# Gate and up products in the turned layout, with the gate's factor applied on GpSimd

## The chip, the cores and the metric

The kernel runs on one core of a Trainium2 chip. The metric is the device time of one execution in microseconds (us); lower is better. The core has four engines that compute, each with its own queue that it works through in order: TensorE (PE in the profile; PEld are its weight loads), VectorE (DVE), ScalarE (ACT) and GpSimd (POOL). SyncE (SP) issues the DMAs. The engines meet only at semaphores.

## The reference

The input `x` is 64 blocks of 64 channels and 512 times, float32. Two layers follow, each a conditioned product and a feed-forward network with quantized activations and ternary weights, added to the input:

```
h0 = cond0(x)                            # 64x64 matrix per block, chosen by index, plus a bias
x  = x + bitlinear(layer_norm(gelu(silu(bitlinear(h0, w1) + b1))), w2) + b2
h1 = cond1(x)                            # 64x64 matrix per block, chosen by index
gate = bitlinear(h1, w_gate)             # act_quant(h1) @ ternary(w_gate).T, 512 -> 2048
up   = bitlinear(h1, w_up)               # 512 -> 2048
x  = x + bitlinear(fwht(silu(gate) * up), w_down)     # Walsh-Hadamard over 2048, then 2048 -> 512
```

`act_quant` scales each row (token) by 127 or 128 over its largest magnitude, rounds, and divides again. `weight_quant` rounds to -1, 0, 1 with the mean magnitude as scale. So the product of rounded integers has to be multiplied by one factor per token and one per weight matrix: for the gate this factor, called `dg`, stands ahead of the silu and can't be left out; for `up` it is put off to the next quantization.

## The kernel before, in words

Two blocks make a tile of 128 rows (tokens) by 512; there are 32 tiles. Each goes through some 30 steps on the four engines, and in every pass of the loop each engine takes the steps of six or seven different tiles, at different stages (`silu_gate(u, i - 7, 0)` is step `silu_gate`, tile i-7, quarter 0). The first 12 passes are written out, with the preparation of the weights between them; then a loop runs two tiles per turn; `finish` holds the last tiles. The order of each engine's queue is written out in `step` and `finish`, one for each engine. The eight PSUM banks are shared by the table `BANKS`, which names the users of a bank in turn with their stage; `bank_free` makes PE wait until the user before was read.

The weights are loaded, their mean magnitude is taken (`MAGNITUDES`, on ACT or DVE), they are rounded (`ROUNDINGS`, on ACT or DVE), clipped and turned on PE, and stay in SBUF as bf16 with the contracted index on the partitions.

The second layer, to which the change belongs, goes like this for a tile:
- `cond1` (PE), `keep_x1` (ACT), `amax_x1` (DVE), `chain_x1` (POOL, five operations on one column: inverse, scale, and the factors `dg` and `cu`), `round_x1` (ACT), `turn_x1` (PE, four transposes), `take_x1` (DVE).
- `gate` and `up2` (PE, line 1949): for each quarter of 512 outputs four products, with the turned tile as weights and 512 columns of `gate_t` or `up_t` moving. The result has the tokens on the partitions.
- `silu_gate` (ACT, L996) reads a gate quarter from PSUM and applies silu with `dg` as scale, one number per partition. `gate_up` (DVE, L1472) multiplies by the up quarter in place.
- `turn_inter` (PE, f32 transposes through L1937) turns the quarter, `take_inter` (ACT, L1005) copies it from PSUM, `had128` (PE, L2002) multiplies by a 128x128 Hadamard matrix, which gives the tokens back to the partitions.
- The other factor 16 of the Walsh-Hadamard transform is four butterfly stages on DVE: `butterfly1` from PSUM (with `keep_low` on ACT), `butterfly2` to `butterfly4` between the SBUF tiles `fly0` and `fly1` (L1394, L1395, each a sum and a difference over 1024 elements). `amax_y` (L1502) takes the largest magnitude.
- `chain_out` (POOL), `round_y` (ACT, L1032), `turn_y` (PE), `take_y` (ACT, L1015), `down` (PE), `residual2` (DVE, L1514), `store_y` (SP).

The first layer of other tiles runs in between: `keep_x0`, `square_x0`, `round_x0`, `take_x0`, `silu_h`, `gelu_h`, `square_h`, `square_v`, `round_h`, `take_h` on ACT; `amax_x0`, `scale_up1`, `centre`, `norm`, `amax_v`, `residual1` on DVE; `chain_x0`, `mean_h`, `rstd_h`, `chain_h`, `residual_bias` on POOL; `cond0`, `turn_x0`, `up1`, `turn_h`, `second` on PE. `square_h` waits for `mean_h`, `centre` for `square_h`, `cond1` for `residual1`.

## Time and profile before

| | |
|---|---|
| median of 3 runs | 1028.33 us (1025.44 to 1028.79) |
| profiled execution | 1026.7 us, span 1024.9 us |
| busy: PE, DVE, ACT, POOL | 928.1, 922.2, 925.3, 433.2 us |
| mean granted clock of TensorE | 0.975 of full speed |
| HBM | 43.39 MB read, 8.39 MB written, 51 GB/s |

The span runs from the first to the last instruction. A row of the timeline gives start, duration, engine, line, operation, result and inputs, and how long the engine was idle ahead of it and for whom. Operations in one queue overlap: the next one starts some 0.1 us before the last is counted as ended (on PE 0.2 to 0.3 us), so the distance from start to start is what an operation costs its engine.

### The profile page before, as it was taken

To read this page: it belongs to the slowest core of one execution; us is meant where nothing else is said; L and a number is where in the kernel's file an instruction comes from. 1 tells how busy PE (TensorE), PEld (TensorE's weight loads), DVE (VectorE), ACT (ScalarE), POOL (GpSimd) and SP (SyncE) were. 2 spreads that over 40 slices of the span, in tenths; PEclk is the share of its full clock that TensorE was granted. 3 is DMA by queue.
4 is the path that set the end of the run, shared out by engine and by line. 5 is a ranking of instruction groups with operands and counts; after the bars stand their busy time and mean duration, and the time that the engine had idled before them with its cause. 6 is when DMAs were issued, how large, how long until landed. Compare 5 with 4: busy or idle time off the path is not lost. (4 is left out here: it accounts for less than half of the span.)

```text
span 1024.9 us, 19523 instructions
## 1 busy us (share of the span) xinstructions
PE 928.1 (91%) x5840; PEld 553.9 (54%) x5939; DVE 922.2 (90%) x968; ACT 925.3 (90%) x1071; POOL 433.2 (42%) x814
## 2 busy tenths in 40 slices
PE   1557699999999999999999999999999999999897
PEld 0434455555555555555555555555555555555564
DVE  2988789999999999999999999999999999999975
...
DMA packets 32495, 52.33 MB, mean 51 GB/s; under 512 B 12228, under 2 KB 12484, under 8 KB 31044
## 3 DMA queue, kind: packets, MB, share of 16 engines
...
q14 instruction: 20, 0.16, 0.1%
HBM read 43.39 MB, written 8.39 MB: 51 GB/s over the span
## 5 line engine op out<-in xcount | busy, mean ns | idle before, releaser
L1949 PE MATMUL pB<-gate_up_t,xq_t 128*128 128x512 bf16 x993 | 235.2, 379 | 2.3 <-ACT arena L1005 0.5
L1949 PEld LDWEIGHTS pB<-gate_up_t,xq_t 128*128 128x128 bf16 x1024 | 98.7, 98 | 114.2 <-ACT arena L1005 0.9
L1949 PE MATMUL pB<-w_t,xq_t 128*128 128x512 bf16 x505 | 132.5, 385 | 17.6 <-ACT arena L996 10.9
L1937 PE MATMUL pB<-ident,arena 128*128 128x128 f16 (+1 forms) x1520 | 131.9, 238 | 5.0 <-DVE arena L1521 1.5
L2002 PE MATMUL pB<-had,arena 128*128 128x128 f32 x1024 | 133.4, 278 | 1.2 <-ACT arena L1005 0.7
L1937 PEld LDWEIGHTS pB<-ident,arena 128*128 128x128 f16 (+1 forms) x1520 | 120.0, 113 | 25.3 <-DVE arena L1472 2.6
L2002 PEld LDWEIGHTS pB<-had,arena 128*128 128x128 f32 x1024 | 125.1, 192 | 14.7 <-ACT arena L996 5.0
L2020 PE MATMUL pB<-down_t,arena 128*128 128x512 bf16 x480 | 124.7, 383 | 3.0 <-DVE arena L1528 0.8
L2020 PE MATMUL pB<-w_t,hq_t 128*128 128x512 bf16 x483 | 120.5, 381 | 4.3 <-ACT hq_t L974 1.4
L1394 DVE TENSOR_TENSOR arena<-arena 128x1024 f32<-128x1024 f32 x96 | 117.4, 1223 | 3.6 <-PE pB L1937 0.8
L1395 DVE TENSOR_TENSOR arena<-arena 128x1024 f32<-128x1024 f32 x96 | 116.8, 1217 | 0.0
L1414 DVE SCALAR_TENSOR_TENSOR arena<-pB,col,b_rows 128x512 f32<-128x512 f32 x124 | 92.0, 742 | 3.2 <-PE pB L1949 3.2
L1949 PEld LDWEIGHTS pB<-w_t,xq_t 128*128 128x128 bf16 x512 | 48.0, 99 | 85.0 <-ACT arena L996 24.3
L996 ACT ACTIVATE arena<-pB,col 128x512 f32<-128x512 f32 x128 | 83.8, 682 | 10.0 <-PE pB L1949 9.6
L1472 DVE TENSOR_TENSOR arena<-arena,pB 128x512 f32<-128x512 f32 x128 | 83.4, 679 | 9.2 <-PE pB L1949 5.6
L574 POOL TENSOR_SCALAR col<-col 128x1 f32<-128x1 f32 x32 | 13.5, 423 | 175.2 <-ACT scratch L928 175.0
L1005 ACT ACTIVATE arena<-pB 128x512 f32<-128x512 f32 x128 | 77.7, 608 | 7.5 <-PE pB L1937 7.4
L2020 PEld LDWEIGHTS pB<-w_t,hq_t 128*128 128x128 bf16 x512 | 46.5, 98 | 66.5 <-ACT hq_t L974 19.3
L967 ACT ACTIVATE arena<-arena,col 128x2048 f32<-128x2048 f32 x31 | 62.1, 2004 | 20.1 <-POOL col L642 20.0
L1434 DVE SCALAR_TENSOR_TENSOR arena<-arena,col,lnb_rows 128x2048 f32<-128x2048 f32 x31 | 72.9, 2352 | 4.2 <-POOL col L617 1.2
L1015 ACT ACTIVATE arena<-pB,powers 128x1024 bf16<-128x1024 f16 x62 | 68.9, 1115 | 8.0 <-PE pB L1937 8.0
L2020 PEld LDWEIGHTS pB<-down_t,arena 128*128 128x128 bf16 x512 | 47.9, 99 | 48.8 <-issue 9.6
...
## 6 DMA issues: line engine op xcount, KB each, us to landing
...
```

Of the source, the lines that this page charges most:

```text
L996: nc.scalar.activation(inter[:, n * D:(n + 1) * D], bank("gate", n)[:, :], ACT.Silu, scale=c("dg", tile % 2)).then_inc(silu1_ready, 1)
L1005: nc.scalar.activation(inter_t[:, 4 * n:4 * n + 4, :].rearrange("p h t -> p (h t)"), bank("inter", n)[:, :], ACT.Copy).then_inc(it_ready[n ...
L1015: nc.scalar.activation(hq1_t[:, 8 * n:8 * n + 8, :].rearrange("p k t -> p (k t)"), bank("y", n)[:, :].bitcast(F16), ACT.Relu, scale=-1.0, ...
L1394: nc.vector.tensor_tensor(s, a, b, ALU.add).then_inc(fly_done, 1)
L1395: nc.vector.tensor_tensor(d, a, b, ALU.subtract).then_inc(fly_done, 1)
L1414: nc.vector.scalar_tensor_tensor(hid_of(u, tile)[:, cols], bank("up1", n)[:, :], c("d0", tile % 2), b1_rows[:, cols], ALU.mult, ALU.add).t ...
L1434: nc.vector.scalar_tensor_tensor(h, h, c("rstd", tile % 2), lnb_rows[:, :], ALU.mult, ALU.add)\
L1472: nc.vector.tensor_tensor(inter[:, cols], inter[:, cols], bank("up2", n)[:, :], ALU.mult)\
L1937: last = nc.tensor.transpose(dst[:, b * P:(b + 1) * P], src[:, (first + b) * P:(first + b + 1) * P], eye[:, :])
L1949: last = nc.tensor.matmul(dst[:, :], x_t[:, k, :], w_t[:, k, n * D:(n + 1) * D], start=(k == 0), stop=(k == KD - 1))
L2002: last = nc.tensor.matmul(bank("had", n)[:, b * P:(b + 1) * P], inter_t[:, 4 * n + b, :], had[:, :], start=(b == 0), stop=(b == 3), skip_g ...
L2020: last = nc.tensor.matmul(dst[:, :], x_t[:, k, :], w_t[:, k, :], start=(k == 0 and starts), stop=(k == KI - 1))
```

## The change

Gate and up are multiplied the other way round: 128 columns of the weights are the stationary operand, the turned tile moves (128 columns), and the result has the outputs on the partitions and the tokens along the row. A quarter is 16 products in place of 4. That is the layout that `had128` needs, so `turn_inter` and `take_inter` go, and `gate_up` writes straight into `inter_t`.

The factor `dg` is now needed along the row. `turn_d` (PE) turns the column of factors, spread over 128 columns, into 128 equal rows; `take_d` (ACT) copies them to SBUF. For each gate quarter `keep_gate` (ACT) copies the product from PSUM, `scale_gate` (POOL) multiplies by the rows of factors, and `silu_gate` (ACT) works in SBUF without a scale.

The last butterfly stage is split: POOL does the first quarter of the columns, DVE the other three (`butterfly4_quarter`, `butterfly4`). `amax_most_of_y` takes the maximum of the three quarters and puts it next to the fourth in memory, and `amax_y` runs over the fourth and that number.

All orders, the bank table and the distribution of the weights' preparation are new: ACT takes 19 of 20 magnitudes (17 before) and 9 of 20 roundings (13). The loop starts at pass 10 in place of 12.

```diff
-    LOOP_FROM, LOOP_TO = 12, TILES
+    LOOP_FROM, LOOP_TO = 10, TILES
...
+        d_rows = sb("d_rows", [P, P])
...
+        most_and_quarter = arena[:, 5 * INNER - 1:5 * INNER + D]
...
+            def butterfly4_quarter(u, tile):
+                pool.wait_ge(fly_done, done(u, tile, 10, 8))
+                v, w = (x[:, 0:D].rearrange("p (a b n) -> p a b n", b=2, n=P) for x in (fly0, fly1))
+                nc.gpsimd.tensor_tensor(w[:, :, 0, :], v[:, :, 0, :], v[:, :, 1, :], ALU.add).then_inc(fly_quarter, 1)
+                nc.gpsimd.tensor_tensor(w[:, :, 1, :], v[:, :, 0, :], v[:, :, 1, :], ALU.subtract).then_inc(fly_quarter, 1)
+
+            def scale_gate(u, tile, n):
+                pool.wait_ge(gate_kept, done(u, tile, 4, n + 1))
+                if n == 0:
+                    pool.wait_ge(d_ready, done(u, tile, 1))
+                part = inter[:, n * D:(n + 1) * D].rearrange("p (h t) -> p h t", h=4)
+                nc.gpsimd.tensor_tensor(part, part, d_rows.rearrange("p (a t) -> p a t", a=1).to_broadcast([P, 4, P]),
+                                        ALU.mult).then_inc(gate_scaled, 1)
...
-            def silu_gate(u, tile, n):
+            def take_d(u, tile):
+                act.wait_ge(d_turned, done(u, tile, 1))
+                if has(u, tile - 1):
+                    act.wait_ge(gate_scaled, done(u, tile - 1, 4))
+                nc.scalar.activation(d_rows[:, :], bank("d")[:, 0:P], ACT.Copy).then_inc(d_ready, 1)
+
+            def keep_gate(u, tile, n):
                 act.wait_ge(gate_done, done(u, tile, 4, n + 1))
-                if n == 0:
-                    act.wait_ge(chain1, done(u, tile, 5, 4))
...
-                    act.wait_ge(it_done, done(u, tile - 1, 4, n + 1))
-                nc.scalar.activation(inter[:, n * D:(n + 1) * D], bank("gate", n)[:, :], ACT.Silu,
-                                     scale=c("dg", tile % 2)).then_inc(silu1_ready, 1)
-
-            def take_inter(u, tile, n):
...
+                    act.wait_ge(inter_ready, done(u, tile - 1, 4, n + 1))
+                nc.scalar.activation(inter[:, n * D:(n + 1) * D], bank("gate", n)[:, :], ACT.Copy).then_inc(gate_kept, 1)
+
+            def silu_gate(u, tile, n):
+                act.wait_ge(gate_scaled, done(u, tile, 4, n + 1))
+                nc.scalar.activation(inter[:, n * D:(n + 1) * D], inter[:, n * D:(n + 1) * D], ACT.Silu)\
+                    .then_inc(silu1_ready, 1)
...
-                nc.vector.tensor_tensor(inter[:, cols], inter[:, cols], bank("up2", n)[:, :], ALU.mult)\
-                    .then_inc(inter_ready, 1)
+                if has(u, tile - 1):
+                    dve.wait_ge(had_done, done(u, tile - 1, 4, n + 1))
+                nc.vector.tensor_tensor(inter_t[:, 4 * n:4 * n + 4, :].rearrange("p h t -> p (h t)"), inter[:, cols],
+                                        bank("up2", n)[:, :], ALU.mult).then_inc(inter_ready, 1)
...
             def butterfly4(u, tile):
-                butterfly(u, tile, 3, fly1, fly0)
+                dve.wait_ge(fly_done, done(u, tile, 10, 8))
+                (a, b), (s, d) = pair(fly0[:, D:], 0), pair(fly1[:, D:], 0)
...
+            def amax_most_of_y(u, tile):
+                dve.wait_ge(fly_done, done(u, tile, 10))
+                nc.vector.tensor_reduce(fly0[:, INNER - 1:INNER], fly1[:, D:], AX.X, ALU.max, apply_absolute_value=True)\
+                    .then_inc(ymost_ready, 1)
...
             def amax_y(u, tile):
+                dve.wait_ge(ymost_ready, done(u, tile, 1))
+                dve.wait_ge(fly_quarter, done(u, tile, 2))
...
+            def product_t(dst, x_t, w_t, n, product_sem):
+                for b in range(4):
+                    at = (4 * n + b) * P
+                    for k in range(KD):
+                        last = nc.tensor.matmul(dst[:, b * P:(b + 1) * P], w_t[:, k, at:at + P], x_t[:, k, :],
+                                                start=(b == 0 and k == 0), stop=(b == 3 and k == KD - 1), skip_group_check=True)
+                last.then_inc(product_sem, 1)
+
+            def turn_d(u, tile):
+                pe.wait_ge(chain1, done(u, tile, 5, 4))
+                bank_free("d", 0, u, tile)
+                nc.tensor.transpose(bank("d")[:, 0:P], c("dg", tile % 2).to_broadcast([P, P]), ident[:, :])\
+                    .then_inc(d_turned, 1)
...
-                product(bank("gate", n), xq1_t, gate_t, n, gate_done)
+                product_t(bank("gate", n), xq1_t, gate_t, n, gate_done)
...
-                product(bank("up2", n), xq1_t, up_t, n, up2_done)
+                product_t(bank("up2", n), xq1_t, up_t, n, up2_done)
```

The new orders are shown at three places, each of them a stretch of the pass that repeats in the loop.

ACT, from `gelu_h` on, before. `L949` is `gelu_h`, `L996` `silu_gate`, `L956` `square_h`, `L922` `keep_x0`, `L1032` `round_y`, `L1005` `take_inter`, `L1015` `take_y`:

```order
L949 ACTIVATE arena,col<-arena 128x2048
L996 ACT_TABLE_LOAD
L996 ACTIVATE arena<-pB,col 128x512
L956 ACTIVATE scratch,col<-arena,col 128x2048
L996 ACTIVATE arena<-pB,col 128x512 x2
L922 ACTIVATE xc<-pB,bias_col 128x512
L1032 ACTIVATE arena<-arena,col 128x2048
L1005 ACTIVATE arena<-pB 128x512
L1015 ACTIVATE arena<-pB,powers 128x1024
```

The same stretch now. `L1008` is `gelu_h`, `L1061` `keep_gate`, `L1052` `take_d`, `L981` `keep_x0`, `L1066` `silu_gate`, `L1015` `square_h`, `L1093` `round_y`:

```order
L1008 ACTIVATE arena,col<-arena 128x2048
L1061 ACTIVATE arena<-pB 128x512
L1052 ACTIVATE d_rows<-pB 128x128
L981 ACTIVATE xc<-pB,bias_col 128x512
L1061 ACTIVATE arena<-pB 128x512
L1066 ACT_TABLE_LOAD
L1066 ACTIVATE arena<-arena 128x512
L1061 ACTIVATE arena<-pB 128x512
L1015 ACTIVATE scratch,col<-arena,col 128x2048
L1066 ACTIVATE arena<-arena 128x512
L1093 ACTIVATE arena<-arena,col 128x2048
```

Three copies, `take_d` and `keep_x0` moved ahead of `square_h`, and each silu stands two or more places behind its copy.

POOL, from the last steps of `chain_x1` to the first of `rstd_h`, before. `L666` and `L673` are steps 2 and 3 of `chain_x1`, `L649` the last of `chain_h`, `L605` `mean_h`, `L690` to `L698` `chain_out`, `L613` `rstd_h`:

```order
L666 TENSOR_SCALAR col<-col 128x1
L673 TENSOR_SCALAR col<-col,wcol 128x1
L649 TENSOR_SCALAR col<-col,wcol 128x1
L605 TENSOR_SCALAR col<-col 128x1
L690 TENSOR_SCALAR col<-col 128x1
L694 TENSOR_TENSOR col<-col,powers 128x1
L698 TENSOR_SCALAR col<-col 128x1
L613 TENSOR_SCALAR col<-col 128x1
```

The same stretch now. `L676`, `L683`, `L690` are steps 2 to 4 of `chain_x1`, `L608` the last of `chain_x0`, `L566` and `L567` the quarter butterflies, `L575` `scale_gate`, `L615` `mean_h`, `L700` to `L708` `chain_out`, `L623` `rstd_h`:

```order
L676 TENSOR_SCALAR col<-col 128x1
L683 TENSOR_SCALAR col<-col,wcol 128x1
L608 TENSOR_SCALAR col<-col,wcol 128x1
L690 TENSOR_SCALAR col<-col,wcol 128x1
L566 TENSOR_TENSOR arena<-arena 128x2x128
L567 TENSOR_TENSOR arena<-arena 128x2x128
L575 TENSOR_TENSOR arena<-arena,d_rows 128x512 x2
L615 TENSOR_SCALAR col<-col 128x1
L700 TENSOR_SCALAR col<-col 128x1
L704 TENSOR_TENSOR col<-col,powers 128x1
L708 TENSOR_SCALAR col<-col 128x1
L575 TENSOR_TENSOR arena<-arena,d_rows 128x512
```

`mean_h` now stands behind two quarter butterflies and two `scale_gate`; the third `scale_gate` is behind `chain_out` and ahead of `rstd_h`.

PE, from the gate's first product to the Hadamard product, before. `L1949` is `up1` (with `w_t`) or gate and up (with `gate_up_t`), `L1937` a transpose, `L2047` and `L2020` `down`, `L2002` `had128`:

```order
L1949 MATMUL pB<-gate_up_t,xq_t 128x512 x24
L1949 MATMUL pB<-w_t,xq_t 128x512 x4
L1949 MATMUL pB<-gate_up_t,xq_t 128x512 x4
L1937 MATMUL pB<-ident,arena 128x128 x28
L1949 MATMUL pB<-gate_up_t,xq_t 128x512 x4
L2047 MATMUL pB<-sum_rows,sum_factors 128x512
L2020 MATMUL pB<-down_t,arena 128x512 x4
L2002 MATMUL pB<-had,arena 128x128 x4
```

The same stretch now. `L2091` is `turn_d`, `L2083` gate and up, `L2053` `up1`, `L2117` `had128`, `L2041` a transpose of `turn_y`:

```order
L2091 MATMUL pB<-ident,col 128x128
L2083 MATMUL pB<-xq_t,gate_up_t 128x128 x64
L2053 MATMUL pB<-w_t,xq_t 128x512 x8
L2083 MATMUL pB<-xq_t,gate_up_t 128x128 x48
L2053 MATMUL pB<-w_t,xq_t 128x512 x4
L2117 MATMUL pB<-had,arena 128x128 x8
L2041 MATMUL pB<-ident,arena 128x128 x8
L2083 MATMUL pB<-xq_t,gate_up_t 128x128 x16
```

The 16 transposes of `turn_inter` are gone (12 of them are in the 28 of before), and two quarters of `had128` come ahead of the last gate quarter, whose 16 products stand between the two halves of `turn_y`.

## Rows read from the trace of the kernel before

**Rows 1.** The page: busy time, share of the span and count of instructions.

```profile
PE 928.1 (91%) x5840; PEld 553.9 (54%) x5939; DVE 922.2 (90%) x968; ACT 925.3 (90%) x1071; POOL 433.2 (42%) x814
```

**Rows 2.** Timeline of ACT, L1032: start, duration, both in us, operation.

```profile
162.03 2.01 ACT L1032 ACTIVATE arena<-arena,col 128x2048 f32<-128x2048 f32 x1
...
893.09 2.01 ACT L1032 ACTIVATE arena<-arena,col 128x2048 f32<-128x2048 f32 x1
```

**Rows 3.** Windows, five tiles: length, busy us by engine, clock, DMA, GB/s.

```profile
410.00:550.00 140.00, 136.68 (x849) 80.12 (x863) 132.43 (x136) 134.69 (x160) 68.87 (x125) 1.00 0.10 30
```

**Rows 4.** Timeline of ACT, a wait and the next operation.

```profile
538.71 2.00 ACT L967 ACTIVATE arena<-arena,col 128x2048 f32<-128x2048 f32 x1 [0.61 <-POOL col L642]
540.71 0.60 ACT L981 ACTIVATE xc<-pB 128x512 f32<-128x512 f32 x1
```

**Rows 5.** Timeline of DVE, parts of one tile.

```profile
515.29 1.23 DVE L1394 TENSOR_TENSOR arena<-arena 128x1024 f32<-128x1024 f32 x1
516.43 1.22 DVE L1395 TENSOR_TENSOR arena<-arena 128x1024 f32<-128x1024 f32 x1
...
527.87 2.35 DVE L1424 SCALAR_TENSOR_TENSOR arena<-arena,col,g_rows 128x2048 f32<-128x2048 f32 x1
530.32 2.35 DVE L1434 SCALAR_TENSOR_TENSOR arena<-arena,col,lnb_rows 128x2048 f32<-128x2048 f32 x1
532.59 0.68 DVE L1399 TENSOR_REDUCE col<-xc 128x1 f32<-128x512 f32 x1
...
533.78 2.28 DVE L1439 TENSOR_REDUCE col<-arena 128x1 f32<-128x2048 f32 x1
535.97 0.74 DVE L1414 SCALAR_TENSOR_TENSOR arena<-pB,col,b_rows 128x512 f32<-128x512 f32 x1
537.84 0.75 DVE L1514 SCALAR_TENSOR_TENSOR arena<-pB,col,x 128x512 f32<-128x512 f32 x1 [1.13 <-issue]
538.73 0.75 DVE L1452 SCALAR_TENSOR_TENSOR x<-pB,col,xb 128x512 f32<-128x512 f32 x1
```

**Rows 6.** Timeline of PE: products, transposes, counts at the end.

```profile
507.47 1.03 PE L2020 MATMUL pB<-down_t,arena 128*128 128x512 bf16 x4
508.34 0.60 PE L1937 MATMUL pB<-ident,arena 128*128 128x128 f32 x4
508.77 1.03 PE L2020 MATMUL pB<-down_t,arena 128*128 128x512 bf16 x4
...
512.69 1.11 PE L2002 MATMUL pB<-had,arena 128*128 128x128 f32 x8
513.64 1.06 PE L1937 MATMUL pB<-ident,arena 128*128 128x128 f16 x16
514.53 1.08 PE L1931 MATMUL pB<-x,cw 128*128 128x512 f32 x2
```

**Rows 7.** Groups of ACT by line and form: busy us, mean ns, idle before.

```profile
L996 ACT ACTIVATE arena<-pB,col 128x512 f32<-128x512 f32 x128 | 83.8, 682 | 10.0 <-PE pB L1949 9.6
...
L1005 ACT ACTIVATE arena<-pB 128x512 f32<-128x512 f32 x128 | 77.7, 608 | 7.5 <-PE pB L1937 7.4
...
L928 ACT ACTIVATE scratch<-xc 128x512 bf16<-128x512 f32 x32 | 19.9, 623 | 0.1
...
L899 ACT ACTIVATE low_half<-arena 128x2048 bf16<-128x2048 f32 x9 | 17.1, 1903 | 1.1 <-DMA arena<-in_L_ffn_w_up_dram 0.7
```

**Rows 8.** Timeline of POOL: `residual_bias`, and three one-column operations beside butterflies.

```profile
511.04 1.28 POOL L565 TENSOR_TENSOR xb<-xb,b_rows 128x512 f32<-128x512 f32 x1
...
515.35 1.22 POOL L666 TENSOR_SCALAR col<-col 128x1 f32<-128x1 f32 x1
516.54 1.25 POOL L673 TENSOR_SCALAR col<-col,wcol 128x1 f32<-128x1 f32 x1
517.75 2.34 POOL L649 TENSOR_SCALAR col<-col,wcol 128x1 f32<-128x1 f32 x1
```

**Rows 9.** Line L649 of POOL: count, duration ns minimum, median, maximum.

```profile
L649 POOL TENSOR_SCALAR col<-col,wcol x32: 267/2341/2342, 90.9 to 960.6; 128x1 f32<-128x1 f32 x32
```

More of the change, by code:

```diff
@@ L1035, in step @@
             def step(u, i):
+                if has(u, i - 4):
+                    round_x0(u, i - 4)
+                if first(u, i - 2):
+                    round_weight(W2, 0)
+                if has(u, i - 6):
+                    take_h(u, i - 6, 0)
+                if has(u, i - 4):
+                    take_x0(u, i - 4)
+                if has(u, i - 6):
+                    take_h(u, i - 6, 1)
+                if has(u, i - 7):
+                    round_x1(u, i - 7)
+                if first(u, i - 3):
+                    round_weight(GATE, 0)
@@ new lines, in step @@
+                if has(u, i - 5):
+                    gelu_h(u, i - 5)
+                if has(u, i - 7):
+                    keep_gate(u, i - 7, 0)
+                    take_d(u, i - 7)
+                if first(u, i - 3):
+                    round_weight(GATE, 1)
+                if first(u, i - 1):
+                    magnitude(W2, 1)
+                if has(u, i - 3):
+                    keep_x0(u, i - 3)
+                if has(u, i - 7):
+                    keep_gate(u, i - 7, 1)
+                    silu_gate(u, i - 7, 0)
+                    keep_gate(u, i - 7, 2)
@@ new lines, in step @@
+                if first(u, i - 1):
+                    magnitude(W2, 2)
+                if first(u, i - 3):
+                    magnitude(UP, 0)
+                if has(u, i - 7):
+                    silu_gate(u, i - 7, 2)
+                if first(u, i - 2):
+                    magnitude(GATE, 1)
+                    magnitude(GATE, 0)
+                if has(u, i - 8):
+                    take_y(u, i - 8, 1)
+                if has(u, i - 7):
+                    keep_gate(u, i - 7, 3)
@@ L1148, in finish @@
+                take_h(0, 26, 0)
+                take_x0(0, 28)
+                take_h(0, 26, 1)
                 round_x1(0, 25)
                 gelu_h(0, 27)
+                take_d(0, 25)
+                keep_gate(0, 25, 0)
+                keep_x0(0, 29)
+                keep_gate(0, 25, 1)
                 silu_gate(0, 25, 0)
+                keep_gate(0, 25, 2)
+                square_h(0, 27)
                 silu_gate(0, 25, 1)
-                square_h(0, 27)
+                square_x0(0, 29)
@@ L1190, in finish @@
-                keep_low(0, 26, 0)
-                keep_low(0, 26, 1)
-                take_inter(0, 26, 3)
+                silu_gate(0, 26, 3)
+                silu_h(0, 29)
+                keep_x1(0, 27)
+                round_h(0, 28)
                 round_x0(0, 30)
-                round_h(0, 28)
-                keep_x1(0, 27)
+                take_h(0, 28, 0)
                 take_x0(0, 30)
-                silu_h(0, 29)
-                take_h(0, 28, 0)
                 keep_x0(0, 31)
+                round_x1(0, 27)
@@ L1247, in finish @@
                 round_x1(0, 29)
-                take_h(0, 30, 1)
                 gelu_h(0, 31)
+                keep_gate(0, 29, 0)
+                take_d(0, 29)
+                keep_gate(0, 29, 1)
                 silu_gate(0, 29, 0)
+                keep_gate(0, 29, 2)
+                square_h(0, 31)
                 silu_gate(0, 29, 1)
+                round_y(0, 28)
+                keep_low(0, 29, 0)
                 silu_gate(0, 29, 2)
-                square_h(0, 31)
-                take_inter(0, 29, 0)
@@ L1638, in step @@
-                if has(u, i - 4):
-                    scale_up1(u, i - 4, 1)
                 if has(u, i - 7):
@@ L2383, in finish @@
-                gate(0, 30, 3)
                 up2(0, 30, 1)
```

1474 lines of the change are left out of this document (734 added, 740 removed), and 41 rows, old and new, of the table LAST_USERS.

## The prediction, made before the changed kernel had run

> **What bounds the kernel now.** I read the page first: PE, ACT and DVE are each busy for 90 to 91% of the span, POOL for 42% [rows 1]. No engine stands out, so the next question is how long one tile takes in the middle. `round_y` (ACT L1032) runs once per tile; its first start is at 162.03 us and the one 26 tiles later at 893.09 us, which is 28.12 us per tile [rows 2]. So 731 us of the span are 26 equal tiles; 162 us lie ahead of them (weights, filling the pipeline) and 132 us behind.
>
> A window of five tiles (410 to 550 us) gives the busy time per tile: PE 136.68/5 = 27.3, ACT 134.69/5 = 26.9, DVE 132.43/5 = 26.5, POOL 68.87/5 = 13.8 us, at the full granted clock, 1.00, which is the level of 2.4 GHz [rows 3]. Of the 28.12 us ACT is therefore idle for about 1.2, and one stop of 0.61 us is the wait of `round_h` (L967) for POOL's L642 [rows 4]. DVE is idle for 1.13 us ahead of `residual2` (L1514) [rows 5]. The three engines are nearly full at once, and the tile ends when a ring of waits over all four closes. A change that relieves one engine is worth little unless the ring gets shorter; no tile can fall below ACT's own work.
>
> **PE.** Gate and up are now 128 products of 128 columns per tile where they were 32 of 512. From one row's start to the next, four 512-wide products take 508.34 - 507.47 = 0.87 us, 0.217 each, so 32 of them 6.9 us [rows 6]. The trace of before has no bf16 product of 128 columns that loads new weights each time; two neighbours bound it. The 16-bit transposes are the same pair, a load of 128x128 and 128 columns: 16 from 513.64 to 514.53, 0.056 us each [rows 6]. The f32 pairs of `had128` take (513.64 - 512.69)/8 = 0.12 us [rows 6]. Between 128 x 0.056 = 7.2 and 128 x 0.12 = 15.4 us I take 7.2, since type, load and columns are those of the first. `turn_inter` goes: 16 f32 transposes at (508.77 - 508.34)/4 = 0.11 us are 1.8 us [rows 6]; `turn_d` adds one, 0.1 us. Sum: 27.3 + 0.3 - 1.8 + 0.1 = 25.9 us, 1.4 less. At the upper end it would be 34.1.
> On the 0.056 us, the Trainium skill speaks against me: "TensorE: Matmul & The Clock Gate", section "Back-to-back issue gap", gives about 81 ns per product of 128 columns in streams where every product has its own weight load. The row of transposes, which have a load each too, shows 56 ns. By the page the 128 products would be 10.4 us and PE 29.1 us (an estimate).
>
> **ACT.** Four `silu_gate` from PSUM (682 ns) and four `take_inter` (608 ns) become four `keep_gate`, a plain copy from PSUM of the form of `take_inter`, four `silu_gate` from SBUF to SBUF, nearest to `square_x0` (623 ns), and `take_d`, 128 columns, between nothing and 0.6, taken as 0.2 [rows 7]. 4 x (0.608 + 0.623) + 0.2 against 4 x (0.682 + 0.608): 5.12 against 5.16. ACT's work does not change, 26.9 us, and there are still two table loads per tile, for gelu and for silu.
>
> **DVE.** `butterfly4` keeps three quarters: two operations of 768 where 1024 elements follow each other after 1.14 us [rows 5], about 0.87 each, 0.5 less. `amax_y` splits into 1536 and 513 elements; 2048 took 2.19 (533.78 to 535.97) and the two operations of 512 from 532.59 to 533.78 took 0.6 us each [rows 5], so 1.65 + 0.6 = 2.25, 0.06 more. DVE: 26.1 us.
>
> **POOL.** Four `scale_gate` of 128x512 with two SBUF inputs are the form of `residual_bias`, 1.28 us [rows 8]: 5.1 us. The two quarter butterflies are half as wide, 0.64 each; bounds are 0.27 (a one-column operation) and 1.28. POOL's 13.8 us contain waits: L666, L673 and L649 take 1.22, 1.25 and 2.34 us [rows 8], where L649 alone has a minimum of 0.267 [rows 9]; the first two end at 516.57 and 517.79, just behind the DVE butterflies that ended at 516.52 and 517.65 [rows 5, 8]. So POOL stands still while DVE reads two tensors from SBUF. That is 4.0 us of the 13.8. The new total is 13.8 + 5.1 + 1.3 = 20.2 us of 28, not full, but it is now in the path of every gate quarter, and the two quarter butterflies are released at the same moment as DVE's `butterfly4`, which reads two SBUF tensors.
> "SBUF — State Buffer", section "SBUF: two separate sides" (the Trainium skill), states that such operations take the shared ports as an exclusive lock, and that whichever starts first blocks the other, DVE too. The rows show POOL blocked; DVE blocked by POOL is shown by no row here. By the rule a quarter that starts first delays DVE, not POOL.
>
> **The ring after the change**, walked along the new queues. Between `silu_gate` 1 and the next `keep_x1`, ACT's queue holds three operations of 2048 columns (1.90 [rows 7] less the 0.1 by which each laps the next, so 1.8 to 1.9), two of 1024 (about 1.0, between 512 and 2048) and six of 512 (0.5): 10.7 us. The rest of its 26.9 us, from `keep_x1` over `round_h`, `round_x0`, `take_h`, `take_x0`, `round_x1`, gelu, `keep_gate` 0 to 2 and `silu_gate` 0 to `square_h` and `silu_gate` 1, is 16.2; 0.3 less if the small hand-overs that count as busy do not return: 15.9. From `silu_gate` 1 the way to the next `keep_x1` goes over DVE: `gate_up` 0.6, `centre` 2.3, `scale_up1` 0.66 (0.74 less 0.08), `norm` 2.27, `gate_up` 0.6, `amax_v` 2.19, `residual2` 0.75 [rows 5], then from `residual1` over `cond1` to `keep_x1`, which took from 538.73 to 540.71, 2.0 us [rows 4, 5], and 0.15 for hand-overs: 11.5. The ring: 27.4 to 27.7 us. The work that ACT has queued meanwhile, 10.7, ends 0.8 before that, so `keep_x1` will wait.
> Beside it lies a way over POOL. `butterfly2` starts about when `round_x0` does. From there: four butterflies 4.7, `take_x1` 0.35, `butterfly4` 1.75, then, if POOL waits for `butterfly4` as L649 waited for its neighbours, the last step of `chain_x1` 0.3, two quarters 1.3, two `scale_gate` 2.6, `mean_h` with its hand-over 0.5, and `square_h`: 11.5 us. On ACT the same stretch is 10.9. Then the ring is 0.6 longer, up to 28.3; if POOL gets in between, nothing is added. Of 27.4 to 28.3 I take 27.7: 26 x 0.42 = 11 us gained.
>
> **Ends.** Ahead of the loop ACT takes two magnitudes more (1.90 us, L899) and four roundings less (2.0, a scaled copy of 2048 columns like L967) [rows 4, 7], and DVE the opposite: ACT 4.2 us less, DVE no more than 1. ACT is the busier one there, so 3 us less, between 8 less and 5 more, since the loads stand in another order. At the end the last tile's quarter passes copy, POOL, silu, product where it passed silu, product, turn, copy (about 3.4 against 2.6 us), while PE has 1.4 us less per tile in the last three tiles, where ACT waits for it: 1 us less, between 4 less and 3 more.
> Sum on the profiled execution: 1026.7 - 11 - 3 - 1 = 1011.7 us. The median of the runs shown is 1.6 us above that execution; so 1013.
>
> **Rivals.**
> - Slower: POOL's queue becomes the ring. If a quarter butterfly costs as much as `residual_bias`, 1.28 us [rows 8], the way over POOL grows by 1.3 to 12.8, the tile to 29.3, and the time to 1026.7 + 26 x 1.2 - 4 = 1054; with half of that, 28.65 per tile, 1037. It decides from 11.6 us on that way, where the tile is as long as before. For it: L649 lost two DVE operations in a row. Against: the four `scale_gate` stand where DVE works from PSUM or reduces, and `residual_bias` in such a place took 1.28 us without a wait.
> - PE: the 128-wide products do not run at the pace of transposes. From 0.074 us on (9.5 us for the 128) PE has more to do than 28.12 us. Midway between the two rows, at 0.088 us, PE has 30.0 us: 1026.7 - 4 + 26 x 1.9 = 1072; at the f32 pace 34.1 us and 1178. For it: the sums go four times into the same columns of PSUM, which no transpose does. Against: the row of transposes.
> By the rule of the page on TensorE the tile would take PE's 29.1 us and the kernel 1026.7 - 4 + 26 x 1.0 = 1049 (an estimate).
> - No difference: each stop that goes is replaced by another of its length (`keep_x1` waits for DVE where `round_h` waited for POOL), 28.1 per tile; only the ends remain, 1023 to 1030.
> - A large gain: the waits all fall within queues' slack, and ACT's 26.9 us set the tile: 1026.7 - 26 x 1.2 - 4 = 991.
>
> **Chances.** Forecast (27.3 to 27.9 per tile, 1003 to 1022) 0.46; large gain 0.12; no difference 0.16; POOL 0.18; PE 0.08. About 0.3%, 3 us, is what a measurement tells from no change. Faster: 0.46 + 0.12 and a small part of the case of no difference, 0.60; same 0.13; slower 0.27. The range leaves out the far ends of both sides: 996 to 1043; the forecast's own is 1003 to 1022.
>
> **What would show it.** Right: the 16 products of a gate quarter span about 1.1 us; `round_y` repeats every 27.4 to 28.0 us; ACT's `keep_x1` or `square_h` has the longest wait, `round_h` none; the quarter butterflies take over 1 us because they begin beside `butterfly4`, or `butterfly4` starts late. Wrong: PE products spaced by 0.08 us or more, with ACT and DVE waiting for gate and up; `square_h` waiting over 1 us for `mean_h`, with POOL nearly without idle time; or DVE's two-input operations lengthened beside `scale_gate`.

## The result, and the profile after

| | before | after |
|---|---|---|
| median (6 runs each, on one chip) | 1027.22 us | 1023.64 us |
| range | 1025.44 to 1028.79 | 1022.93 to 1025.69 |
| profiled execution, span | 1026.7, 1024.9 us | 1025.69, 1023.8 us |

The ratio is 0.9969 with a 95% interval of 0.9955 to 0.9983: the change makes the kernel 0.31% faster. The prediction was 1013 us; the gain is 3.6 us where 14 to 15 were forecast. The profiled execution of after is the slowest of its six.

The first line of the page of after has each engine's busy time, to be held against [rows 1]:

```profile
PE 891.8 (87%) x8405; PEld 636.6 (62%) x8531; DVE 936.7 (91%) x1002; ACT 916.5 (90%) x1103; POOL 728.1 (71%) x1006
```

The same window of 140 us as [rows 3] (columns: window, length, busy us and count of PE, PEld, DVE, ACT, POOL, granted clock, DMA share, GB/s):

```profile
410.00:550.00 140.00, 131.75 (x1262) 93.70 (x1280) 136.02 (x141) 134.88 (x167) 114.91 (x157) 1.00 0.10 30
```

By the five tiles of [rows 3], PE has 26.35 us per tile (27.3 before), DVE 27.2 (26.5), ACT 27.0 (26.9), POOL 23.0 (13.8). The timeline of ACT has `round_y` (L1093 now), which answers to [rows 2]: tiles 0, 1, 3, 23 and 26, and the last.

```profile
161.72 1.99 ACT L1093 ACTIVATE arena<-arena,col 128x2048 f32<-128x2048 f32 x1
191.82 1.99 ACT L1093 ACTIVATE arena<-arena,col 128x2048 f32<-128x2048 f32 x1
...
247.67 1.99 ACT L1093 ACTIVATE arena<-arena,col 128x2048 f32<-128x2048 f32 x1
...
805.07 1.99 ACT L1093 ACTIVATE arena<-arena,col 128x2048 f32<-128x2048 f32 x1
...
889.74 2.00 ACT L1093 ACTIVATE arena<-arena,col 128x2048 f32<-128x2048 f32 x1 [0.56 <-POOL col L708]
...
1013.48 1.15 ACT L1093 ACTIVATE arena<-arena,col 128x1024 f32<-128x1024 f32 x1 [13.43 <-POOL col L708]
```

From tile 3 to tile 23 a tile takes (805.07 - 247.67)/20 = 27.87 us; the same 20 tiles of before take 28.125. That distance is called "the tile" below, for every kernel. So 0.25 us per tile are gained. But tile 0 to tile 1 takes 30.10 us (28.09 before), which eats eight tiles' gain, and the last three of the 26 take 84.7 us, 0.2 more than before. Over all 26 tiles 728.0 us are left of 731.1. Ahead of tile 0 after is 0.3 us shorter (161.72 against 162.03), behind tile 26 it is 2.3 longer (1023.8 - 889.74 = 134.1 against 131.8). 0.3 + 3.0 - 2.3 = 1.0, the difference of the two profiled executions.

PE's timeline over one tile, with the waits in brackets:

```profile
512.74 0.62 PE L2041 MATMUL pB<-ident,arena 128*128 128x128 f16 x8 [0.83 <-ACT arena L1026]
...
514.79 0.81 PE L2135 MATMUL pB<-w_t,hq_t 128*128 128x512 bf16 x3 [0.52 <-ACT hq_t L1033]
...
518.36 3.74 PE L2083 MATMUL pB<-xq_t,gate_up_t 128*128 128x128 bf16 x64
522.14 1.67 PE L2053 MATMUL pB<-w_t,xq_t 128*128 128x512 bf16 x7
...
534.65 1.03 PE L2135 MATMUL pB<-w_t,hq_t 128*128 128x512 bf16 x4
535.70 1.16 PE L2117 MATMUL pB<-had,arena 128*128 128x128 f32 x8
536.86 1.10 PE L2070 MATMUL pB<-x,cw 128*128 128x512 f32 x2
...
540.54 0.62 PE L2041 MATMUL pB<-ident,arena 128*128 128x128 f16 x8 [0.83 <-ACT arena L1026]
```

The 64 products take (522.14 - 518.36)/64 = 0.059 us each. From `turn_h` 0 at 512.74 to `cond1` at 536.86 PE stops only for the 0.52 and for 0.16 us; then it waits 0.83 us for `round_h` (L1026), and `turn_h` 0 comes again 27.80 us after the first. Now ACT and DVE in the same tile; L1040 is `keep_x1`, L1026 `round_h`, L1518 `residual1`, L1542 `gate_up`, here quarter 1:

```profile
482.26 0.60 ACT L1040 ACTIVATE xc<-pB 128x512 f32<-128x512 f32 x1 [0.54 <-PE pB L2070]
482.75 1.99 ACT L1026 ACTIVATE arena<-arena,col 128x2048 f32<-128x2048 f32 x1
...
498.65 0.69 DVE L1542 TENSOR_TENSOR arena<-arena,pB 128x512 f32<-128x512 f32 x1 [0.35 <-ACT arena L1066]
...
508.17 0.75 DVE L1518 SCALAR_TENSOR_TENSOR x<-pB,col,xb 128x512 f32<-128x512 f32 x1 [0.20 <-DVE arena L1599]
...
510.20 0.60 ACT L1040 ACTIVATE xc<-pB 128x512 f32<-128x512 f32 x1 [0.55 <-PE pB L2070]
```

That is the ring that the prediction walked: 16.39 us on ACT up to `gate_up` 1, 11.55 over DVE and `cond1` back to `keep_x1`, 27.94 in this tile. Seen from ACT and DVE it closes. Seen from PE, PE's own queue closes as well.

Last, the two engines at the last butterfly stage (DVE L1575 and L1576 are `butterfly4`, POOL L566 and L567 the quarters):

```profile
517.75 0.72 POOL L566 TENSOR_TENSOR arena<-arena 128x256 f32<-128x256 f32 x1
...
517.93 1.36 DVE L1575 TENSOR_TENSOR arena<-arena 128x768 f32<-128x768 f32 x1
...
518.43 1.45 POOL L567 TENSOR_TENSOR arena<-arena 128x256 f32<-128x256 f32 x1
...
519.21 1.49 DVE L1576 TENSOR_TENSOR arena<-arena 128x768 f32<-128x768 f32 x1
520.62 0.74 DVE L1480 SCALAR_TENSOR_TENSOR arena<-pB,col,b_rows 128x512 f32<-128x512 f32 x1
```

DVE needs 2.69 us from the first start to the next operation, not 1.74. In the tail there is one tile whose quarters POOL had done by 985.2 us; there the same two operations took 0.95 us each:

```profile
986.58 0.95 DVE L1575 TENSOR_TENSOR arena<-arena 128x768 f32<-128x768 f32 x1
987.44 0.95 DVE L1576 TENSOR_TENSOR arena<-arena 128x768 f32<-128x768 f32 x1
```

So the two engines take turns, and DVE is held up by POOL: semaphores are not the only place where these two meet.

### The profile page after: what moved, and what is told of

Its sections match the earlier page's. It is cut to its first block and busy times, and to the rows that moved or that the text cites. A ratio compares the mean times of both kernels' runs of the same rounds, so it can differ in the third digit from the quotient of the medians.

```text
span 1023.8 us, 25109 instructions
## 1 busy us (share of the span) xinstructions
PE 891.8 (87%) x8405; PEld 636.6 (62%) x8531; DVE 936.7 (91%) x1002; ACT 916.5 (90%) x1103; POOL 728.1 (71%) x1006
## 5 line engine op out<-in xcount | busy, mean ns | idle before, releaser
L2083 PE MATMUL pB<-xq_t,gate_up_t 128*128 128x128 bf16 x4096 | 245.9, 219 | 1.4 <-DVE xq_t L1530 1.4
L2083 PEld LDWEIGHTS pB<-xq_t,gate_up_t 128*128 128x128 bf16 x4096 | 236.1, 98 | 13.4 <-DVE xq_t L1530 2.2
L575 POOL TENSOR_TENSOR arena<-arena,d_rows 128x512 f32<-128x512 f32 x128 | 166.2, 1308 | 61.2 <-ACT arena L1061 36.6
L2117 PEld LDWEIGHTS pB<-had,arena 128*128 128x128 f32 x1024 | 126.6, 191 | 37.4 <-DVE arena L1542 13.2
L2117 PE MATMUL pB<-had,arena 128*128 128x128 f32 x1024 | 134.0, 278 | 4.0 <-DVE arena L1542 2.3
L2135 PE MATMUL pB<-w_t,hq_t 128*128 128x512 bf16 x478 | 124.6, 382 | 12.9 <-ACT hq_t L1033 10.0
L2053 PE MATMUL pB<-w_t,xq_t 128*128 128x512 bf16 x452 | 115.3, 383 | 7.9 <-DVE arena L1480 2.2
L2135 PE MATMUL pB<-down_t,arena 128*128 128x512 bf16 x480 | 111.5, 383 | 5.3 <-issue 5.3
L2041 PE MATMUL pB<-ident,arena 128*128 128x128 f16 x1008 | 77.5, 221 | 34.7 <-ACT arena L1026 27.4
L1542 DVE TENSOR_TENSOR arena<-arena,pB 128x512 f32<-128x512 f32 x128 | 87.1, 681 | 16.4 <-ACT arena L1066 16.3
L2041 PEld LDWEIGHTS pB<-ident,arena 128*128 128x128 f16 x1008 | 61.5, 99 | 62.8 <-ACT arena L1026 51.7
L2135 PEld LDWEIGHTS pB<-down_t,arena 128*128 128x128 bf16 x512 | 47.8, 99 | 61.1 <-issue 9.8
L1066 ACT ACTIVATE arena<-arena 128x512 f32<-128x512 f32 x128 | 80.0, 625 | 4.6 <-POOL arena L575 4.1
L1061 ACT ACTIVATE arena<-pB 128x512 f32<-128x512 f32 x128 | 75.3, 590 | 8.7 <-PE pB L2083 8.4
L2135 PEld LDWEIGHTS pB<-w_t,hq_t 128*128 128x128 bf16 x512 | 46.5, 98 | 57.1 <-ACT hq_t L1033 8.6
L1460 DVE TENSOR_TENSOR arena<-arena 128x1024 f32<-128x1024 f32 x64 | 78.6, 1228 | 2.9
L2053 PEld LDWEIGHTS pB<-w_t,xq_t 128*128 128x128 bf16 x512 | 47.4, 99 | 51.4 <-DVE arena L1480 2.7
L1461 DVE TENSOR_TENSOR arena<-arena 128x1024 f32<-128x1024 f32 x64 | 77.9, 1217 | 0.0
L1093 ACT ACTIVATE arena<-arena,col 128x2048 f32<-128x2048 f32 (+1 forms) x32 | 62.9, 1965 | 16.2 <-POOL col L708 16.2
```

Source lines behind the costliest of these rows:

```text
L575: nc.gpsimd.tensor_tensor(part, part, d_rows.rearrange("p (a t) -> p a t", a=1).to_broadcast([P, 4, P]), ALU.mult).then_inc(gate_scaled, 1)
L1061: nc.scalar.activation(inter[:, n * D:(n + 1) * D], bank("gate", n)[:, :], ACT.Copy).then_inc(gate_kept, 1)
L1066: nc.scalar.activation(inter[:, n * D:(n + 1) * D], inter[:, n * D:(n + 1) * D], ACT.Silu)\
L1460: nc.vector.tensor_tensor(s, a, b, ALU.add).then_inc(fly_done, 1)
L1461: nc.vector.tensor_tensor(d, a, b, ALU.subtract).then_inc(fly_done, 1)
L1542: nc.vector.tensor_tensor(inter_t[:, 4 * n:4 * n + 4, :].rearrange("p h t -> p (h t)"), inter[:, cols], bank("up2", n)[:, :], ALU.mult).th ...
```

## The experiments

The first theory was the ring of the prediction: ACT and DVE close it, PE's relief lies beside it. Its rival was that the blocking at the butterflies sets the tile. All kernels were timed in 5 rounds beside before; the ratio is to before, with its 95% interval. e4, e5, e9, e10 and e12 leave out a part of the computation, to see how much time hangs on it; the others compute everything.

| kernel | median us | ratio | tile us |
|---|---|---|---|
| after | 1023.64 | 0.9969 (0.9955 to 0.9983) | 27.87 |
| e1 quarters back on DVE | 1024.25 | 0.9970 (0.9959 to 0.9982) | 27.87 |
| e2 gate_up 2 late | 1051.41 | 1.0235 (1.0219 to 1.0251) | 28.95 |
| e3 PE + 0.87 | 1045.00 | 1.0175 (1.0158 to 1.0192) | 28.70 |
| e4 ACT's copies short | 1025.93 | 0.9980 (0.9968 to 0.9991) | 27.84 |
| e5 PE - 0.65 | 1024.57 | 0.9979 (0.9969 to 0.9988) | 27.83 |
| e6 before, PE + 0.87 | 1051.23 | 1.0243 (1.0227 to 1.0260) | 28.98 |
| e7 round_h first | 1050.39 | 1.0234 (1.0219 to 1.0249) | 28.75 |
| e8 round_h and amax_v first | 1052.18 | 1.0251 (1.0235 to 1.0266) | 28.81 |
| e9 e4 and e5 together | 1018.72 | 0.9912 (0.9896 to 0.9928) | 27.53 |
| e10 before, PE - 0.65 | 1017.10 | 0.9899 (0.9884 to 0.9915) | 27.80 |
| e11 the end changed | 1022.58 | 0.9953 (0.9940 to 0.9966) | 27.87 |
| e12 e9 and e1 together | 1013.29 | 0.9865 (0.9847 to 0.9883) | 27.22 |

**e1: is it the blocking at the butterflies?**

```diff
-                (a, b), (s, d) = pair(fly0[:, D:], 0), pair(fly1[:, D:], 0)
+                (a, b), (s, d) = pair(fly0, 0), pair(fly1, 0)
...
-                nc.gpsimd.tensor_tensor(w[:, :, 0, :], v[:, :, 0, :], v[:, :, 1, :], ALU.add).then_inc(fly_quarter, 1)
-                nc.gpsimd.tensor_tensor(w[:, :, 1, :], v[:, :, 0, :], v[:, :, 1, :], ALU.subtract).then_inc(fly_quarter, 1)
+                pool.sem_inc(fly_quarter, 2)
```

> The kernel after, but the two quarter butterflies of POOL are given back to DVE (butterfly4 whole, 1024 columns per operation). Ring theory: butterfly4 lies ahead of the point where DVE waits 0.26 to 0.35 us for silu_gate 1, and the ring does not pass it, so the time stays within 3 us of the kernel after (1021 to 1027), although the two DVE operations shrink from 2.6 us (490.06 to 492.67) to about 2.3. Contention theory (the two engines' blocking of each other sets the tile): the 0.33 us per tile come back, 26 x 0.33 = 9 us, 1015 or less.

The tile stays at 27.87. The window shows what came free, 0.4 us per tile on DVE and 4.5 on POOL:

```profile
410.00:550.00 140.00, 131.78 (x1266) 93.83 (x1284) 134.11 (x142) 134.91 (x166) 92.41 (x147) 1.00 0.10 30
```

The whole `butterfly4` takes 2.27 us from its first start to the next operation, less than three quarters of it beside POOL (2.69); L1574 and L1575 are `butterfly4` here:

```profile
514.61 1.22 DVE L1574 TENSOR_TENSOR arena<-arena 128x1024 f32<-128x1024 f32 x1
515.74 1.22 DVE L1575 TENSOR_TENSOR arena<-arena 128x1024 f32<-128x1024 f32 x1
516.88 0.74 DVE L1479 SCALAR_TENSOR_TENSOR arena<-pB,col,b_rows 128x512 f32<-128x512 f32 x1
```

The blocking is real and does not set the tile of after.

**e2: shorten the ring on DVE.** In the queues of `step`:

```diff
 DVE: norm(i-5)
-     gate_up(i-7, 2)
      amax_v(i-5), residual2(i-8), residual1(i-6)
+     gate_up(i-7, 2)
 PE:  second(i-6, 3)
-     had128(i-7, 2), cond1(i-6), had128(i-7, 3)
+     cond1(i-6), had128(i-7, 2), had128(i-7, 3)
```

> The kernel after, with two orders changed: on DVE gate_up 2 stands behind residual1 and no longer between norm and amax_v; on PE cond1 stands ahead of had128 2. No work is added or removed. Ring theory: 0.6 us leave the way from silu_gate 1 to keep_x1, whose wait of 0.55 us goes; the tile falls from 27.94 to about 27.4 and the time by 10 to 14 us, to 1010 to 1014. Contention theory, or PE as the bound: nothing is gained, 1021 to 1027.

Both theories missed: 1.08 us per tile more. Its timeline on DVE and PE:

```profile
520.78 0.75 DVE L1599 SCALAR_TENSOR_TENSOR arena<-pB,col,x 128x512 f32<-128x512 f32 x1 [0.25 <-PE pB L2135]
521.83 0.75 DVE L1518 SCALAR_TENSOR_TENSOR x<-pB,col,xb 128x512 f32<-128x512 f32 x1 [0.30 <-PE pB L2135]
...
522.73 1.10 PE L2070 MATMUL pB<-x,cw 128*128 128x512 f32 x2 [1.18 <-DVE x L1518]
...
524.81 0.69 DVE L1556 TENSOR_TENSOR arena<-low_half,pB 128x512 f32<-128x512 f32 x1 [1.04 <-issue]
```

DVE reached `residual2` and `residual1` early only to wait for `down` 3 and `second` 3 (L2135): PE was no earlier. PE then stood 1.18 us at `cond1`, with `had128` 2 now behind it, and DVE's `butterfly1` stood 1.04.

**e3: load PE.** `up1` 3 is computed twice:

```diff
+                if n == 3:
+                    for k in range(KD):
+                        nc.tensor.matmul(bank("up1", n)[:, :], xq0_t[:, k, :], w1_t[:, k, n * D:(n + 1) * D],
+                                         start=(k == 0), stop=(k == KD - 1))
                 product(bank("up1", n), xq0_t, w1_t, n, up1_done)
```

> The kernel after, but PE computes the last quarter of up1 twice (four products of 512 columns more per tile, 0.87 us; the output is unchanged). Ring theory: PE's 26.35 us per tile become 27.2, under the 27.94 that the ring takes, and up1 3 is not on it: 1021 to 1028. PE theory (PE's work still sets the tile, its waits being small): 26 x 0.87 = 22 us more, 1046.

The tile grows by 28.70 - 27.87 = 0.83 of the 0.87 us. The ring as the only limit falls: PE has no slack, though its busy share fell to 87%. PE's waits belong to a chain that begins and ends on PE: `turn_h`, PE's queue down to `cond1` (`residual1` on DVE runs beside `had128` 2), `keep_x1` and `round_h` (ACT), `turn_h`.

**e4: shorten the ring on ACT.**

```diff
-                nc.scalar.activation(inter[:, n * D:(n + 1) * D], bank("gate", n)[:, :], ACT.Copy).then_inc(gate_kept, 1)
+                w = D if first(u, tile) or n == 3 else P
+                nc.scalar.activation(inter[:, n * D:n * D + w], bank("gate", n)[:, 0:w], ACT.Copy).then_inc(gate_kept, 1)
```

> The kernel after, but keep_gate 0 to 2 copy only 128 of their 512 columns (from the second tile on; the rest of the gate is left out of the computation). Ring theory: these three copies stand between keep_x1 and square_h on ACT; each falls from 0.48 us to about 0.16, so the ring is 0.96 shorter, 27.0; DVE's 27.2 us of work then takes over, 27.2 to 27.5 per tile: 1005 to 1013. Contention theory: ACT's work is not what the tile waits for, 1021 to 1027.

Nothing is gained (27.84). The waits of DVE in one tile (495 to 523 us; columns: who, for whom, us in total, times, longest) are down to one, at `residual1` for PE's `second`:

```profile
DVE x L1519 <- PE pB L2136: 0.3, 1, 0.3
```

In after its longer wait was the 0.35 us at `gate_up` 1, for ACT; that one is gone. With ACT's part shorter, PE's chain holds the tile at the same length.

**e5: relieve PE.** `up1` 3 is one product of four:

```diff
-                product(bank("up1", n), xq0_t, w1_t, n, up1_done)
+                if n < 3:
+                    product(bank("up1", n), xq0_t, w1_t, n, up1_done)
+                else:
+                    nc.tensor.matmul(bank("up1", n)[:, :], xq0_t[:, 0, :], w1_t[:, 0, n * D:(n + 1) * D], start=True,
+                                     stop=True).then_inc(up1_done, 1)
```

> The kernel after, but the last quarter of up1 is one product instead of four (three quarters of that sum are left out of the computation): 0.65 us less on PE per tile, at the place where e3 added 0.87. e3 added 21 us, 0.8 per tile, so the first ring theory has fallen. PE theory (the tile is PE's queue: its work and the few waits in it): the slope of e3 goes on, 26 x 0.65 = 17 us less, about 1007. Two-ring theory (PE's queue sets the tile, but the ring over ACT and DVE, gate_up 1 to keep_x1, is only 0.1 to 0.2 us shorter): the tile falls to 27.7 or 27.8 and the time by 0 to 6 us, 1018 to 1024.

Nothing is gained either (27.83): adding work to PE costs in full, taking it away brings nothing. The waits in one tile (495 to 523 us) show the other ring closing, `gate_up` 1 for ACT and, new, `cond1` for DVE's `residual1`:

```profile
DVE arena L1542 <- ACT arena L1066: 0.3, 1, 0.3
...
PE pB L2074 <- DVE x L1518: 0.2, 1, 0.2
```

**e6 and e10: the same two edits on before.**

> The kernel BEFORE, with the last quarter of up1 computed twice as in e3 (0.87 us more on PE per tile, output unchanged). If PE's queue set the tile before the change too: 26 x 0.87 = 22 us more, about 1050, and the change then relieved the bound itself, so that its gain went elsewhere. If before was set by the ring over POOL's chain, round_h, ACT and DVE, with PE's 0.8 us of idle time as slack: 0 to 12 us more, 1028 to 1040.

> The kernel BEFORE with the last quarter of up1 cut to one product of four, 0.65 us less on PE (part of the computation left out). e6 added 0.87 us there and the tile grew by 0.83. If PE alone set before's tile: 26 x 0.65 = 17 us less, about 1010. If a second ring stood right beside it in before too: 0 to 6 us less, 1021 to 1028; then a relief of PE alone, which is what the change gives, could not be worth more than that.

In before the 0.87 us cost 28.98 - 28.125 = 0.85 per tile. The 0.65 us less bring 28.125 - 27.80 = 0.32, which lies between the two expectations: half of the relief arrives, then a second limit holds before too. The ring over POOL's chain and `round_h` fits: in the five tiles from 410 to 550 us of e10 `round_h` waits 0.6 us for POOL in each, as in [rows 4], and `amax_x1` (DVE L1457) now waits for `keep_x1` (L981), which stands right behind `round_h`:

```profile
ACT arena L967 <- POOL col L642: 3.0, 5, 0.6
DVE col L1457 <- ACT xc L981: 3.0, 5, 0.7
```

The wait of `round_h` is as long in before itself, where PE sets the tile, so it does not prove which ring the second limit is; that was not tested. What e6 and e10 show is that PE's queue set before's tile, and that this relief of PE was worth 0.3 us per tile there.

**e7 and e8: shorten PE's wait for round_h.** ACT and DVE orders of e7. On PE `turn_x0` moves behind `second` 0, and `second` 1 and 2 move ahead of `up1` 0 and `turn_x1`, with the bank table to match. e8 adds the last two lines:

```diff
 ACT: silu_h(i-4)
-     keep_x1(i-6), round_h(i-5) | round_x0(i-4), take_h(i-6, 0), take_x0(i-4), take_h(i-6, 1)
+     round_h(i-5), keep_x1(i-6) | take_h(i-6, 0), round_x0(i-4), take_h(i-6, 1), take_x0(i-4)
 DVE: butterfly1(i-8, 0)
-     amax_x1(i-7), butterfly1(i-8, 1)
+     butterfly1(i-8, 1), amax_x1(i-7)
 e8 DVE:  amax_v(i-5) ahead of gate_up(i-7, 2)
 e8 POOL: residual_bias(i-6) ahead of scale_gate(i-7, 3)
```

> The kernel after, with orders changed to shorten PE's wait for round_h: ACT does round_h ahead of keep_x1 and take_h 0 ahead of round_x0, PE's turn_x0 stands behind second 0, DVE's amax_x1 behind butterfly1 1. No work is added or removed. PE theory: PE stops 0.5 to 0.9 us less per tile, 13 to 23 us less, 1001 to 1011. Two-ring theory: the way from gate_up 1 over amax_v and POOL's chain to round_h and back is still 27.8, so 0 to 6 us less, 1018 to 1024.

> As e7, and DVE does amax_v ahead of gate_up 2, POOL residual_bias ahead of scale_gate 3, so that POOL's chain for round_h starts 0.6 to 0.8 us sooner: both rings are shortened at once. Two-ring theory: 27.3 to 27.5 per tile, 1008 to 1014, faster than either kernel. PE theory: as e7. If a third ring or DVE's 27.2 us of work is as close: no better than e7.

Both lose 0.9 us per tile. ACT's waits over five tiles (410 to 550 us) of e7 and of e8:

```profile
ACT xc L1044 <- POOL col L676: 4.8, 5, 1.0
```

```profile
ACT xc L1044 <- POOL col L676: 5.5, 5, 1.1
```

`round_x1` (L1044), which never waited in the five tiles of after, now waits 1.0 us for `chain_x1`, since `keep_x1` and `amax_x1` came later. A chain with no wait was that near. PE now also waits 0.9 us per tile in e7, and 0.7 in e8, at `second` 0 for `take_h`; PE's changed order reaches that place sooner. Which of these waits costs the time was not tested, and the two runs do not tell the theories apart.

**e9: relieve both rings at once**, the edits of e4 and e5 together.

> The edits of e4 and e5 together: keep_gate 0 to 2 copy 128 of 512 columns, the last quarter of up1 is one product of four (both parts of the computation left out). Each alone changed nothing. Two-ring theory: both closed the tile at 27.9; relieved together by 0.96 (ACT's copies) and 0.65 us (PE), the tile falls until DVE's 27.2 us of work and its 0.2 us of waits hold it, 27.3 to 27.6: 26 x 0.3 to 0.6 = 8 to 15 us less than the kernel after, 1009 to 1016. Third-chain theory (something that neither edit touches sets the tile, so that e4 and e5 showed slack): 27.8 to 27.9, 1020 to 1027.

The tile falls to 27.53, 0.34 less, where each edit alone gave 0.03 and 0.04. The median is 4.9 us under after's, less than the tile alone would give (26 x 0.34 = 8.8), and misses the range expected: the first of the 26 tiles takes 31.30 us, 1.2 more than in after. The six runs lie between 1015.0 and 1019.8. What holds this tile is DVE's queue. `centre` (L1491) of two tiles, between which DVE waited for nothing that the view of waits lists:

```profile
494.29 2.35 DVE L1491 SCALAR_TENSOR_TENSOR arena<-arena,col,g_rows 128x2048 f32<-128x2048 f32 x1
...
521.80 2.35 DVE L1491 SCALAR_TENSOR_TENSOR arena<-arena,col,g_rows 128x2048 f32<-128x2048 f32 x1
```

**e12: and then DVE**, e9 with POOL's quarters back on DVE.

> The edits of e9 and of e1 together: ACT's copies and PE's product are short as in e9 (parts of the computation left out), and POOL's two quarter butterflies are back on DVE. If DVE's queue is what holds e9, the 0.4 us per tile by which DVE's busy time fell in e1 (27.2 to 26.8) now show: 26 x 0.3 to 0.4 = 8 to 10 us less than e9. If a third chain holds e9: no difference to e9.

The tile falls by another 0.31 to 27.22, as expected; the time falls by 5.4 us, short of the 8 to 10. What was hidden in e1 now shows: the blocking costs 0.3 us per tile as soon as DVE's queue is the limit. So the kernel after has three limits within 0.35 us: PE's chain and the ring of ACT and DVE at 27.87 (27.84 and 27.83, each with the other relieved), DVE's queue at 27.53.

**e11: the end.**

```diff
-                for _ in range(27):
+                for _ in range(45):
                     nc.tensor.matmul(bank("had", 3)[:, 0:P], ones[:, :], ident[:, :], start=True, stop=True)
```

and for the last tile `scale_gate` 3 on DVE, `keep_gate` 3 ahead of `keep_low` 0.

> The kernel after, only its end changed: the last tile's scale_gate 3 is done by DVE (0.6 us) in place of POOL (1.28), ACT takes keep_gate 3 of that tile ahead of keep_low 0, and the products that PE does in its last wait are 45 in place of 27, so that PE has no 4.35 us pause ahead of the last turn_y. Theory: had128 3 of the last tile no longer waits 1.1 us, and the last 16 transposes take 1.07 us as in before, not 1.89: 1.5 to 2.5 us less, 1021 to 1022.5, the end 132 us as before's. Rival (the end is longer for another reason): under 0.5 us less.

The median is 1022.58, and from the last `round_y` to the end of the span it takes 9.2 us, not 10.4. PE around its last wait, in after and in e11:

```profile
1003.75 6.19 PE L2130 MATMUL pB<-ident,ones 128*128 128x128 f32 x54
1014.29 1.89 PE L2041 MATMUL pB<-ident,arena 128*128 128x128 f16 x16 [4.35 <-DVE arena L1606]
```

```profile
1001.17 10.21 PE L2137 MATMUL pB<-ident,ones 128*128 128x128 f32 x90
1011.69 1.07 PE L2048 MATMUL pB<-ident,arena 128*128 128x128 f16 x16 [0.32 <-DVE arena L1605]
```

And the windows of PE around the transposes (window, length, PE busy and count, granted clock, DMA share, GB/s), of after, then of e11:

```profile
1014.00:1017.00 3.00, 2.38 (x18) 0.55 0.00 0
```

```profile
1011.00:1014.00 3.00, 2.35 (x25) 1.00 0.00 0
```

After 4.35 us of standing still PE had a granted clock of 0.55, near the lower level of 1.2 GHz; with 0.32 us it kept 2.4 GHz. The other half of the edit gave nothing: from the last `round_y` but one to the last it takes 20.99 us, 20.93 in after. e11 has the lowest median of the versions that compute everything, under before by 0.47% (0.34 to 0.60%); its interval overlaps that of after, so it isn't shown to be faster than after.

## Why the prediction was right or wrong

**PE's products: right.** 0.059 us each where 0.056 was taken, 26.35 us per tile where 25.9 was. The rival by the PE bound at 0.074 us or more did not come, and the 81 ns of the Trainium skill ("TensorE: Matmul & The Clock Gate", "Back-to-back issue gap") are not what these rows show.

**ACT: right.** 134.88 us in the window, 134.69 before; `keep_gate` 0.590 and `silu_gate` 0.625 us.

**DVE: wrong.** 26.1 was forecast, 27.2 came. `butterfly4` was put at 0.87 us per operation; it takes 1.28 and 1.41 from start to start. The prediction named this as what the rule on the two sides of SBUF would do (the Trainium skill, "SBUF — State Buffer", "SBUF: two separate sides": whichever starts first blocks the other), and left it out of the sum. The rows agree with the rule: POOL starts at 517.75, 0.18 us ahead of DVE, and DVE's operation takes 1.36 us where it takes 0.95 alone. e1 shows that the miss cost nothing here; e12 shows what it would have cost.

**POOL: low, without effect.** 23.0 us where 20.2 was forecast: `scale_gate` 1.31 us on average (1.28 taken), the quarters 0.72 and 1.45 (0.64 each); the rest was not traced further. `square_h` did not wait for `mean_h` in the five tiles, so the slower rival did not come.

**The ring, 11 us in 26 tiles: the step that failed.** Its DVE part was 11.5 and is 11.55; its ACT part was 16.2 at most and is 16.39, with 0.18 us of waiting for `turn_h`. Out of the range 27.4 to 27.7 came 27.87, and that is 26 x 0.17 = 4.4 us. But the failure is more than a size. The step "the tile ends when a ring of waits over all four closes" took for one ring what were several. The prediction set PE's busy time, 27.3 and then 25.9 us, against the tile, found it below, and never walked PE's queue as a chain of its own. e6 and e10 show that PE's queue did set before's tile, with a second limit 0.3 us behind it: 0.65 us less on PE in the old order brought 0.32 us, and the 1.0 us less of the change brought 0.25. In the new orders two limits stand at 27.87. PE's 1.0 us less work came back as 0.83 us of waiting for `round_h`, which now stands behind `keep_x1` and so behind `cond1`; in before it stood ahead of `keep_x1` [rows 4], and `turn_h`, the 16 f16 transposes at 513.64 us, had no wait [rows 6]. e7 moved `round_h` back: PE then waits for it in none of the five tiles, but the 0.9 us for `take_h` came in its place.

The signs that the prediction named for being right were there: `round_y` every 27.87 us, inside 27.4 to 28.0, `keep_x1` with ACT's longest wait of the tile, none at `round_h`. They could not tell the ring from PE's chain, since both close at that length. The steady tile is inside the forecast's 27.3 to 27.9, too, but at its edge and 0.25 us under before.

**Where the microseconds are.** In the profiled executions 14.0 us are missing: 8.0 in the 26 tiles (11 forecast, 3.0 came), 2.7 ahead of them and 3.3 behind. Of the 8.0, about 4.4 are the steady tile, 2.2 the first tile (30.10 against 27.87) and 1.1 the last three (84.7 against 83.6).

**The first tile of the 26: not seen.** It takes 30.10 us, and 29.7 to 31.4 in all variants of after, against 28.09. PE's `up1` 3 (L2053) waits 1.5 us there until DVE has read the column sums of the down weights out of the bank that the two share. DVE does this once (`keep_sums`): in before at 151.9 to 154.6 us, ahead of this tile and with nobody waiting, in after at 160.3 to 163.1 us, on the edge of it.

```profile
163.35 0.81 PE L2053 MATMUL pB<-w_t,xq_t 128*128 128x512 bf16 x3 [1.51 <-DVE sum_rows L1447]
```

The forecast took the first tile for a steady one; against before's first tile that is 2.0 us. That `keep_sums` is their cause is read from the trace and wasn't tested.

**Ends: wrong by 3.3 us behind the loop, open ahead of it.** 2.3 us were lost where 1 was to be gained. e11, which takes 131.7 us behind tile 26, has them back: 1.1 from the last `round_y` on, with the clock held, and 1.1 in the tile after tile 26, 28.34 us in after and 27.23 in e11. The granted clock from 900 to 920 us was 0.91 in after's execution and 1.00 in e11's, and after's is the slowest of six runs. This shows where after can be shorter, not where before was: before takes 10.9 us from its last `round_y` on, more than after, and its last tiles are spaced otherwise. Part by part the loss stays open. Ahead of tile 0 three profiles with before's preparation have 162.0 to 163.2 us, nine with that of after 158.4 to 163.1, on average 160.6 against 162.7 (e7 and e8, whose orders differ there too, have 165.2 and 165.0). 2.1 us less on average where 3 were forecast: the sign fits, but executions differ by more than that, and it wasn't tested by itself.

**The rivals.** The time fell into the band of the rival of no difference (1023 to 1030), and its reason came close: waits took the place of the work removed. It put the tile at 28.1, though, and the gain into the ends; in the profiled executions it was the other way round.
